# Two layers of graph attention on eight cores: one normalisation of pair 2 rewritten with a weight tile, and a new order on every engine

## The chip, the cores and the metric

The kernel runs on all 8 cores of one Trainium2 chip. Each core works on its own 8 graphs and they exchange nothing. The metric is the device time of the slowest core in microseconds, as a median over runs.

## The reference

64 graphs of 128 nodes with 256 features go through two layers. All graphs share one adjacency matrix.

```
x = LN(x + L0(x))            # LN: mean and variance over the features, no weights
L0(x):  q, k, v = x Wq', x Wk', x Wv'
        rel = adj' * (q k')
        rel / norm(rel over the last axis) @ v
x = LN(x + L1(x))
L1(x):  8 heads of 32: o = softmax(q k' / sqrt(32), masked by adj) v
        o = o @ w_proj + b_proj
        o + (LN(o) * gamma + beta)
```

The inputs, the outputs and all sums are in float32.

## The kernel before

A core's 8 graphs are 4 pairs (p = 0 to 3; s = 0, 1 is the graph in its pair), and a bank of PSUM holds one 128x512 result of a pair. Layer 0 uses Wq'Wk as one matrix `m`. Per pair it goes: `project_u` (x times m), `values0`, `relations`, the mask (`mask_relations`), `transpose_relations` with `sum_squares` for the norm, `layer0_out`, `add_layer0`, `statistics0`, `mean_variance0`, GpSimd's power for the reciprocal deviation (`x1_deviation`), and `make_x1`. Layer 1 goes: `transpose_x1`, `queries`, `keys`, `values`, `scores` (32 small matmuls; for pair 3 one `scores_last` a graph), `maxes` on VectorE, `exps` on ScalarE, `inverses` on VectorE, `normalise` on GpSimd, `transpose_probs` on TensorE, `take_pT` (a copy back to SBUF), `attend`, `project_both`. Scores, maxes, exps, normalise, transposes and copies are done in four quarters a pair, (p, q). A product that needs full accuracy is done as `split_product`: every operand is a rounded part "hi" and a remainder "lo", and three passes of two matmuls each are added; 12 such matmuls make one result of a pair. The hi parts are casts or copies, the lo parts subtractions (line 511 on VectorE, 318 on GpSimd).

The end of a pair, for each graph: `statistics(1, p, s)` (595), `mean_variance` (599), `residual` (act = projected + x1b, line 661, where x1b is x1 + beta from `add_beta`), `centre_o` ((o - mean) * gamma in place, 670), `o_deviation` on GpSimd (372), `add_layer1` (times rstd, plus act, 677), `statistics(2, p, s)`, `mean_variance`, `y1_deviation` on GpSimd (372 and, where ScalarE makes x2, an offset in 392), `make_x2` (494 on ScalarE, 604 on VectorE for pair 3), and the store (305).

Every engine has its steps in an order written out by hand at the end of its block, and works through it in order. Each step begins with the waits on semaphores that it needs; on TensorE a step can carry more waits in brackets (`take_bank`), mostly for a bank of PSUM to be free. Loads are issued by SyncE from one queue, in the order w0, xT0, wv0T, xT1 with adj, xT2, x0, w_qkv, xT3, x1, vectors, x2, w_proj, bias, x3; the stores follow in a fixed order, each waiting for its half pair.

## Time and profile before

| what | us |
|---|---|
| median of 2 runs | 81.2 (81.04 to 81.36) |
| profiled execution, its own time | 81.14 |
| its span on the slowest core, core 2 | 79.3 |
| spans of the eight cores | 78.2 to 79.3 |
| TensorE busy | 69.8 |
| VectorE busy | 62.5 |
| ScalarE busy | 50.4 |
| GpSimd busy | 45.9 |

The span is from the first to the last instruction of a core; 1.84 us of the execution's own time lie around it. Starts are counted from the beginning of the span of core 2 unless another core is named. A duration in a timeline can be longer than the distance to the next instruction of the engine, since instructions overlap; where a step's pace matters, the distance is used.

### The profile page before, as it was taken

How to read it: one execution, taken by the hardware profiler on the slowest of the kernel's cores; microseconds unless marked ns; L12 is line 12 of the kernel's file. 1: busy time of each engine (PE TensorE's matmuls, PEld its weight loads, DVE VectorE, ACT ScalarE, POOL GpSimd, SP SyncE). 2: the span in 40 equal slices, each digit the busy share in tenths (PEclk: the TensorE clock that was granted, in tenths of full speed). 3: DMA queues.
4: the chain of work that ended last, by engine and by line, in shares of the span. 5: the costliest groups of instructions: out<-in, count | busy, mean ns of one | idle time of the engine just before them, and what ended most of it. 6: DMA issues, size and time to landing. Idle time of an engine off the chain costs nothing.

```text
span 79.3 us, 2053 instructions; the slowest of 8 cores (78.2 to 79.3 us)
## 1 busy us (share of the span) xinstructions
PE 69.8 (88%) x690; PEld 61.8 (78%) x690; DVE 62.5 (79%) x265; ACT 50.4 (63%) x190; POOL 45.9 (58%) x69
## 2 busy tenths in 40 slices
PE   6993899999999999999999999999999999995000
PEld 2380789999989989997999889989988999863000
DVE  0001478087989879997999999989998999999980
ACT  6001032663251425999999999999999999684300
POOL 0005910203603199957949249955999876977550
PEclk9999999999999999999999999999999999999975
DMA  0989999980000000000000000000000011003113
...
DMA packets 3222, 5.57 MB, mean 70 GB/s; under 512 B 363, under 2 KB 1387, under 8 KB 3212
## 3 DMA queue, kind: packets, MB, share of 16 engines
...
q8 instruction: 5, 0.08, 0.4%
q14 instruction: 5, 0.04, 0.2%
HBM read 4.40 MB, written 1.05 MB: 69 GB/s over the span
## 4 chain that ended last, share of the span: by engine, by line
PE 63%; DVE 10%; DMA 8%; ACT 7%; issue 4%; POOL 2%; SPq 1%; POOLq 1%; DVEq 0%
PE bank L726 28%; PE bank L896 10%; DMA xT_sb<-packed 8%; PE bank L716 8%; PE bank L904 5%; PE bank L873 5%; ACT prob L474 4%; PE bank L828 3%; PE bank L950 2%; DVE act L604 2%; DVE bank L563 2%; DVE stats_sb L570 2%; POOL rstd L372 2%; ACT x1T_hi L454 1%; DVE bank L670 1%
## 5 line engine op out<-in xcount | busy, mean ns | idle before, releaser
L474 ACT ACTIVATE prob<-bank,nmax 128x128 f32<-128x128 f32 x64 | 22.6, 386 | 0.6 <-DVE nmax L645 0.5
L405 POOL TENSOR_TENSOR prob<-prob,rinv 128x512 f32<-128x512 f32 x16 | 16.5, 1040 | 5.0 <-DVE rinv L651 4.7
L645 DVE CUSTOM_DVE_ANT_0 bank<-bank,mask_sb 128x128 f32<-128x128 f32 x64 | 16.3, 324 | 0.4 <-PE bank L873 0.4
L372 POOL TENSOR_TENSOR rstd<-mean_var,mhalf_c 128x1 f32<-128x1 f32 (+1 forms) x20 | 11.4, 578 | 8.3 <-DVE mean_var L578 6.1
L474 ACT ACTIVATION_READ_ACCUMULATOR prob<-bank,nmax 128x1 f32 x64 | 14.4, 225 | 0.0
L481 ACT COPY prob<-bank 128x512 f32<-128x512 f32 x16 | 9.1, 605 | 1.0 <-PE bank L896 0.7
L896 PE MATMUL bank<-ident,prob 128*128 128x128 f32 x64 | 9.2, 277 | 0.0
L366 POOL TENSOR_TENSOR rnorm<-ssq,mhalf_c 128x2 f32<-128x2 f32 x4 | 3.4, 839 | 10.1 <-ACT bank L449 10.1
L645 DVE DVE_READ_ACCUMULATOR2_ANT nmax<- 128x1 f32 x64 | 9.1, 142 | 0.0
L896 PEld LDWEIGHTS bank<-ident,prob 128*128 128x128 f32 x64 | 7.1, 140 | 0.8 <-issue 0.2
L726 PE MATMUL bank<-x1T_hi,wqk_hi 128*128 128x256 f32 x32 | 7.0, 301 | 0.0
L726 PE MATMUL bank<-x1T_lo,wqk_hi 128*128 128x256 f32 x32 | 6.4, 283 | 0.0
L726 PE MATMUL bank<-x1T_hi,wqk_lo 128*128 128x256 f32 x32 | 6.4, 283 | 0.0
L604 DVE TENSOR_SCALAR act<-bank,mean_var,rstd 128x256 f32<-128x256 f32 x10 | 5.0, 540 | 1.3 <-POOL rstd L372 1.2
L563 DVE SCALAR_TENSOR_TENSOR bank<-bank,rnorm,act 128x256 f32<-128x256 f32 x8 | 3.5, 486 | 2.6 <-PE bank L828 2.6
L726 PEld LDWEIGHTS bank<-x1T_hi,wqk_hi 128*128 128x128 f32 x32 | 5.0, 191 | 0.3 <-issue 0.2
L399 POOL TENSOR_TENSOR x1b<-act,vectors 128x512 f32<-128x512 f32 x4 | 5.1, 1286 | 0.0
L873 PE MATMUL bank<-kT,qT 32*128 32x128 f32 x128 | 5.0, 286 | 0.1
L726 PEld LDWEIGHTS bank<-x1T_hi,wqk_lo 128*128 128x128 f32 x32 | 5.0, 191 | 0.0
L520 DVE COPY m_sb<-bank 128x256 f32<-128x256 f32 x1 | 0.4, 424 | 5.8 <-PE bank L761 5.8
L726 PEld LDWEIGHTS bank<-x1T_lo,wqk_hi 128*128 128x128 f32 x32 | 5.0, 191 | 0.0
L494 ACT ACTIVATE act<-act,offset,rstd 128x256 f32<-128x256 f32 x6 | 3.6, 602 | 2.1 <-POOL offset L392 2.1
...
## 6 DMA issues: line engine op xcount, KB each, us to landing
act<-packed SPq DMA_DIRECT2D x4, 256.0 KB, 10.0
...
xT_sb<-packed SPq DMA_DIRECT2D x3, 256.0 KB, 7.6
wqkv_sb<-packed SPq DMA_DIRECT2D x1, 768.0 KB, 9.8
w_sb<-packed SPq DMA_DIRECT2D x2, 256.0 KB, 3.2
...
wv0T_sb<-packed SPq DMA_DIRECT2D x1, 256.0 KB, 6.8
vectors<-packed SPq DMA_DIRECT2D x1, 256.0 KB, 9.9
```

The costliest lines, as they stand in the source:

```text
L372: nc.gpsimd.tensor_tensor(rstd[i][p][:, graphs], mean_var[i][p][:, graphs, 1], mhalf_c[:, graphs], ALU.pow).then_inc(rstd_done_, 1)
L399: nc.gpsimd.tensor_tensor(x1b[p][:], act[p][:], beta_bc.unsqueeze(1).to_broadcast([N, S, D]), ALU.add).then_inc(x1b_done, 1)
L405: nc.gpsimd.tensor_tensor(rows, rows, in_quarter(rinv, p, q).unsqueeze(len(rows.shape) - 1).to_broadcast(rows.shape), ALU.mult).then_inc(p ...
L474: last = nc.scalar.activation(prob[p][:, r, j], score_of(p, s, c, r), ACT.Exp, bias=nmax[p][:, r, j:j + 1], scale=-1.0, accum_out=rsum[p][ ...
L481: nc.scalar.copy(in_quarter(prob, p, q), transposed(p, q)).then_inc(pT_by_scalar, 1)
L563: last = nc.vector.scalar_tensor_tensor(layer0(p, s), layer0(p, s), rnorm[p][:, s:s + 1], act[p][:, s], ALU.mult, ALU.add)
L604: return nc.vector.tensor_scalar(act[p][:, s], y, mean_var[i][p][:, s, 0:1], rstd[i][p][:, s:s + 1], ALU.subtract, ALU.mult)
L645: last = nc.vector.tensor_tensor_reduce(out=score, in0=score, in1=mask_sb[:], scale=1.0, scalar=LARGEST, op0=ALU.add, op1=ALU.min, accum_o ...
L716: last = nc.tensor.matmul(out_, l, r, start=(c == 0), stop=(c == C - 1))
L726: last = nc.tensor.matmul(out_, l, r, start=(start and n == 0 and c == 0), stop=(stop and n == 2 and c == C - 1))
L873: last = nc.tensor.matmul(score_of(p, s, c, r), qT[p][rows, c, s], kT[p][rows, c, s], start=True, stop=True)
L896: last = nc.tensor.transpose(bank[pT_bank[p][q]][:, n * N:(n + 1) * N], prob[p][:, r, s * C + c], ident[:])
```

## The change

Pair 2's two graphs (`WEIGHTED`) no longer go through `residual`, `centre_o` and `add_layer1` as three VectorE passes. A weight tile gamma * rstd + 1 is written into `act`, for graph 0 by GpSimd and for graph 1 by ScalarE; then VectorE makes (o - mean) * weight in place (`scale_o`), and adds x1b (`add_layer1`). So `act[2]` is written by `weight` and read by `scale_o` where it was written by `residual`.

The order is new on all five engines, as are the banks of PSUM. Copies and splits change engines: `take_m(0)`, the casts of xT1, xT3 and `take_queries(1)`, `take_keys(2)`, `take_queries(3)`, `take_values(1)` go from VectorE to ScalarE; `take_v0(0)`, `take_u(2)`, `take_keys(1)` and two of the sixteen `take_pT`, (0,1) and (1,3), from ScalarE to VectorE; the remainders of xT1 and xT3 from VectorE to GpSimd; `split_wv1_hi` and `split_wp_hi` from GpSimd to ScalarE, `split_wv1_lo` and `split_bias_lo` from GpSimd to VectorE. The moved functions keep their bodies. GpSimd's `constants` goes ahead of its splits of m. The two stores of pair 0 change places. The diff, cut to its core (of the replaced orders the listing above has the old ones):

```diff
@@ -114,30 +114,31 @@
...
+        last_oT_bank = (4, 6)
+        last_pr_bank = (4, 6)
+        score_bank = ((1, 2, 5, 6), (7, 3, 0, 6), (4, 1, 0, 2))
+        pT_bank = ((6, 6, 1, 5), (4, 1, 2, 6), (4, 6, 6, 0), (4, 3, 6, 1))
+        last_score_bank = ((6, 7, 3, 5), (4, 7, 3, 5))
...
+        VECTOR_TAKES_PT = ((0, 1), (1, 3))
...
+        WEIGHTED = ((2, 0), (2, 1))
...
+        weight_done = {at: sem(f"weight{at[0]}{at[1]}_done") for at in WEIGHTED}
+        scaled_done = {at: sem(f"scaled{at[0]}{at[1]}_done") for at in WEIGHTED}
...
+        def nth_unweighted(p, s):
+            return sum((q, s) not in WEIGHTED for q in range(p + 1))
...
-            for p, s in ((0, 1), (0, 0), (1, 0), (1, 1), (2, 0), (2, 1), (3, 0), (3, 1)):
+            for p, s in ((0, 0), (0, 1), (1, 0), (1, 1), (2, 0), (2, 1), (3, 0), (3, 1)):
...
+            def weight(p, s):
+                pool.wait_ge(x1b_done, p + 1)
+                pool.wait_ge(rstd_done[1][s], p + 1)
+                nc.gpsimd.tensor_scalar(act[p][:, s], gamma_bc, rstd[1][p][:, s:s + 1], 1.0, ALU.mult, ALU.add).then_inc(weight_done[p, s], 1)
...
+            constants(); split_m_hi(); split_m_lo(); split_xT_lo(1); relation_norm(0); x1_deviation(0)
+            split_xT_lo(3); relation_norm(1); relation_norm(2); x1_deviation(1); x1_deviation(2); add_beta(0)
+            normalise(0, 3); relation_norm(3); normalise(0, 2); add_beta(1); x1_deviation(3); normalise(0, 0)
+            normalise(0, 1); normalise(1, 3); split_wp_lo(); add_beta(2); add_beta(3); normalise(1, 2)
+            normalise(1, 0); normalise(1, 1); normalise(2, 3); normalise(2, 1); normalise(2, 0); o_deviation(0, 0)
+            normalise(2, 2); o_deviation(0, 1); y1_deviation(0, 0); normalise(3, 1); normalise(3, 0)
+            y1_deviation(0, 1); o_deviation(1, 0); o_deviation(1, 1); normalise(3, 3); normalise(3, 2)
+            o_deviation(2, 0); weight(2, 0); o_deviation(2, 1); y1_deviation(1, 0); y1_deviation(1, 1)
...
+            def weight(p, s):
+                scalar.wait_ge(x1b_done, p + 1)
+                scalar.wait_ge(rstd_done[1][s], p + 1)
+                nc.scalar.activation(act[p][:, s], gamma_bc, ACT.Identity, bias=1.0, scale=rstd[1][p][:, s:s + 1]).then_inc(weight_done[p, s], 1)
+            take_m(0); take_m(1); split_xT_hi(1); split_xT_hi(2); split_wv1_hi(); sum_squares(0); take_u(1)
+            split_xT_hi(3); split_wqk_hi(); split_bias_hi(); take_v0(1); sum_squares(1); split_x1T_hi(0)
+            sum_squares(2); take_keys(0); take_queries(0); take_u(3); split_x1T_hi(1); exps(0, 2); exps(0, 3)
+            take_queries(1); split_wp_hi(); split_x1T_hi(2); sum_squares(3); exps(0, 0); take_pT(0, 3); exps(0, 1)
+            take_pT(0, 2); exps(1, 3); exps(1, 2); split_x1T_hi(3); take_keys(2); take_pT(0, 0); exps(1, 1)
+            exps(1, 0); exps(2, 2); exps(2, 1); take_queries(3); split_oT_hi(0); exps(2, 3); exps(2, 0)
+            take_pT(1, 2); take_values(1); exps(3, 1); take_pT(1, 0); take_pT(1, 1); exps(3, 0); take_pT(2, 0)
+            split_oT_hi(1); take_pT(2, 1); make_x2(0, 0); take_values(2); take_pT(2, 2); take_pT(2, 3); exps(3, 3)
+            split_oT_hi(2); make_x2(0, 1); exps(3, 2); take_values(3); take_pT(3, 1); take_pT(3, 0); take_pT(3, 3)
+            take_pT(3, 2); take_last_oT(0); weight(2, 1); take_last_oT(1); make_x2(1, 0); make_x2(1, 1)
...
+            def take_pT(p, q):
+                dve.wait_ge(pT_made[q], p + 1)
+                nc.vector.tensor_copy(in_quarter(prob, p, q), transposed(p, q)).then_inc(pT_by_vector, 1)
...
-                dve.wait_ge(residual_done[s], p + 1)
+                dve.wait_ge(residual_done[s], nth_unweighted(p, s))
+            def scale_o(p, s):
+                dve.wait_ge(mean_var_done[1][s], p + 1)
+                dve.wait_ge(weight_done[p, s], 1)
+                nc.vector.scalar_tensor_tensor(projected(p, s), projected(p, s), mean_var[1][p][:, s, 0:1],
+                                               act[p][:, s], ALU.subtract, ALU.mult).then_inc(scaled_done[p, s], 1)
+                if (p, s) in WEIGHTED:
+                    dve.wait_ge(scaled_done[p, s], 1)
+                    dve.wait_ge(x1b_done, p + 1)
+                    nc.vector.tensor_tensor(y1_at(p, s), projected(p, s), x1b[p][:, s], ALU.add).then_inc(y1_done[s], 1)
+                    return
-                dve.wait_ge(og_done[s], p + 1)
+                dve.wait_ge(og_done[s], nth_unweighted(p, s))
+            split_wv0_hi(); split_wv0_lo(); take_u(0); take_v0(0); mask_relations(0); split_xT_lo(2); split_wv1_lo()
+            add_layer0(0); make_mask(); mask_relations(1); statistics0(0); mean_variance0(0); take_u(2); make_x1(0)
+            split_wqk_lo(); take_v0(2); mask_relations(2); split_x1T_lo(0); split_bias_lo(); add_layer0(1)
+            statistics0(1); mean_variance0(1); add_layer0(2); statistics0(2); mean_variance0(2); make_x1(1)
+            make_x1(2); maxes(0, 2); split_x1T_lo(1); maxes(0, 3); maxes(0, 1); mask_relations(3); take_v0(3)
+            inverses(0, 3); inverses(0, 2); maxes(0, 0); split_x1T_lo(2); take_keys(1); add_layer0(3)
+            statistics0(3); maxes(1, 3); mean_variance0(3); maxes(1, 2); inverses(0, 0); make_x1(3); inverses(0, 1)
+            take_queries(2); maxes(1, 1); inverses(1, 3); split_x1T_lo(3); maxes(1, 0); take_values(0)
+            inverses(1, 2); maxes(2, 2); maxes(2, 1); take_pT(0, 1); inverses(1, 1); maxes(2, 0); inverses(1, 0)
+            inverses(2, 2); maxes(2, 3); take_keys(3); take_pT(1, 3); split_oT_lo(0); inverses(2, 3); inverses(2, 1)
+            maxes(3, 1); maxes(3, 0); inverses(2, 0); statistics(1, 0, 1); statistics(1, 0, 0)
+            mean_variance(1, 0, 1); mean_variance(1, 0, 0); residual(0, 0); residual(0, 1); centre_o(0, 0)
+            add_layer1(0, 0); centre_o(0, 1); statistics(2, 0, 0); mean_variance(2, 0, 0); inverses(3, 0)
+            add_layer1(0, 1); inverses(3, 1); split_oT_lo(1); maxes(3, 3); statistics(2, 0, 1); maxes(3, 2)
+            mean_variance(2, 0, 1); statistics(1, 1, 1); statistics(1, 1, 0); residual(1, 0); mean_variance(1, 1, 0)
+            mean_variance(1, 1, 1); centre_o(1, 0); split_oT_lo(2); residual(1, 1); inverses(3, 3); add_layer1(1, 0)
+            centre_o(1, 1); inverses(3, 2); add_layer1(1, 1); statistics(2, 1, 0); statistics(1, 2, 0)
+            mean_variance(1, 2, 0); mean_variance(2, 1, 0); statistics(2, 1, 1); statistics(1, 2, 1)
+            mean_variance(1, 2, 1); scale_o(2, 0); mean_variance(2, 1, 1); add_layer1(2, 0); statistics(2, 2, 0)
+            scale_o(2, 1); mean_variance(2, 2, 0); add_layer1(2, 1); statistics(1, 3, 0); statistics(2, 2, 1)
+            mean_variance(1, 3, 0); residual(3, 0); mean_variance(2, 2, 1); statistics(1, 3, 1); centre_o(3, 0)
+            mean_variance(1, 3, 1); residual(3, 1); add_layer1(3, 0); centre_o(3, 1); statistics(2, 3, 0)
+            add_layer1(3, 1); mean_variance(2, 3, 0); statistics(2, 3, 1); mean_variance(2, 3, 1); make_x2(3, 0)
+            make_x2(3, 1)
...
+            relations(0); project_u(1); transpose_relations(0); layer0_out(0); values0(1); relations(1)
+            project_u(2, (ssq_done, 1)); values0(2, (relm_done, 2)); transpose_relations(1, (v0_taken[1], 1))
+            relations(2); transpose_x1(0); layer0_out(1, (ssq_done, 2)); transpose_relations(2); layer0_out(2)
+            queries(0, (x1T_lo_done, 1)); keys(0, (ssq_done, 3)); project_u(3); scores(0); transpose_x1(1)
+            values0(3, (u_taken[3], 1)); relations(3, (x1_done, 3)); queries(1, (x1T_lo_done, 2))
+            transpose_x1(2, (exp_done[2], 1)); transpose_relations(3); keys(1); layer0_out(3, (q_taken[1], 1))
+            transpose_probs(0, 3, (x1T_lo_done, 3)); scores(1, (ssq_done, 4))
+            transpose_probs(0, 2, (exp_done[0], 1)); queries(2, pT_taken[0, 3]); keys(2, pT_taken[0, 2])
+            transpose_x1(3); transpose_probs(0, 0, (exp_done[3], 2)); values(0, (q_taken[2], 1))
+            scores(2, (x1T_lo_done, 4), (exp_done[2], 2), (exp_done[1], 1)); transpose_probs(0, 1, pT_taken[0, 0])
+            queries(3, (exp_done[1], 2)); keys(3, (exp_done[0], 2)); attend(0, (exp_done[2], 3))
+            transpose_probs(1, 3); values(1, (exp_done[1], 3)); scores_last(0, pT_taken[1, 3])
+            transpose_probs(1, 2, (exp_done[3], 3)); project_both(0, (oT_lo_done, 1))
+            transpose_probs(1, 0, (exp_done[0], 3)); transpose_probs(1, 1, (v1_taken[1], 1))
+            values(2, pT_taken[1, 2]); transpose_probs(2, 0, pT_taken[1, 0]); attend(1)
+            transpose_probs(2, 1, (exp_done[0], 4)); scores_last(1, pT_taken[2, 0], (exp_done[1], 4))
+            transpose_probs(2, 3, (y1_done[1], 1)); transpose_probs(2, 2, pT_taken[2, 1])
+            project_both(1, (oT_lo_done, 2)); attend(2); values(3); project_both(2, (oT_lo_done, 3))
+            transpose_probs(3, 1, (exp_done[3], 4)); transpose_probs(3, 0, (exp_done[2], 4))
+            transpose_probs(3, 3, (y1_done[1], 2)); transpose_probs(3, 2, (v1_taken[3], 1)); attend_last(0)
+            attend_last(1); project_last(0, (last_oT_taken[0], 1)); project_last(1, (last_oT_taken[1], 1))
```

## Rows read from the trace of the kernel before

**Rows 1.** The profile page, its first line.
```profile
span 79.3 us, 2053 instructions; the slowest of 8 cores (78.2 to 79.3 us)
```

**Rows 2.** Busy time by stretch: from:to, length, each engine's busy us (instructions), clock, DMA.
```profile
45.00:55.00 10.00, 9.89 (x138) 9.26 (x138) 9.61 (x62) 9.81 (x48) 6.54 (x7) 1.00 0.02 5
55.00:65.00 10.00, 10.00 (x141) 8.97 (x140) 9.65 (x49) 9.76 (x36) 9.32 (x14) 1.00 0.04 13
65.00:72.60 7.60, 7.36 (x76) 6.05 (x74) 7.41 (x28) 5.71 (x18) 5.97 (x12) 1.00 0.13 42
72.60:79.30 6.70, 0.00 (x0) 0.00 (x0) 4.45 (x13) 1.20 (x2) 2.93 (x6) 0.78 0.27 93
```

**Rows 3.** TensorE's timeline: start us, us, what, count, idle before.
```profile
8.29 2.00 PE L716 MATMUL bank<-xT_sb,m_sb 128*128 128x256 f32 x8 [1.69 <-DMA xT_sb<-packed]
...
23.75 0.59 PE L726 MATMUL bank<-x1T_hi,wqk_hi 128*128 128x256 f32 x2
...
71.50 1.03 PE L950 MATMUL bank<-wproj_sb,last_oT 128*128 128x256 f32 x4
```

**Rows 4.** The chain that ended last: start us, us, what.
```profile
33.66 1.40 ACT prob L474 x8
...
36.15 1.13 PE bank L828 x4
...
39.40 4.32 PE bank L726 x36
...
45.13 1.17 PE bank L873 x32
```

**Rows 5.** VectorE's timeline, core 2.
```profile
8.93 0.99 DVE L528 CAST wv_hi<-wv0T_sb 128x512 fp32r<-128x512 f32 x1 [2.72 <-DMA wv0T_sb<-packed]
...
19.91 1.21 DVE L511 TENSOR_TENSOR wqk_lo<-wqkv_sb,wqk_hi 128x1024 fp32r<-128x1024 f32 x1
...
67.98 0.41 DVE L661 TENSOR_TENSOR act<-bank,x1b 128x256 f32<-128x256 f32 x1
...
72.57 0.43 DVE L595 BATCH_NORM_STATS2 stats_sb<-bank 128x6 f32<-128x256 f32 x1
...
76.05 1.15 DVE L604 TENSOR_SCALAR act<-bank,mean_var,rstd 128x256 f32<-128x256 f32 x2
```

**Rows 6.** VectorE's timeline, core 5.
```profile
8.45 2.16 DVE L528 CAST wv_hi<-wv0T_sb 128x512 fp32r<-128x512 f32 x1 [1.56 <-DMA wv0T_sb<-packed]
```

**Rows 7.** GpSimd's timeline, core 2.
```profile
20.42 1.25 POOL L366 TENSOR_TENSOR rnorm<-ssq,mhalf_c 128x2 f32<-128x2 f32 x1 [1.46 <-ACT bank L449]
23.99 0.69 POOL L366 TENSOR_TENSOR rnorm<-ssq,mhalf_c 128x2 f32<-128x2 f32 x1 [2.32 <-ACT bank L449]
...
31.24 1.30 POOL L318 TENSOR_TENSOR wv_lo<-wqkv_sb,wv_hi 128x512 fp32r<-128x512 f32 x1
...
70.72 0.27 POOL L392 TENSOR_SCALAR offset<-mean_var,rstd 128x1 f32<-128x1 f32 x1
```

**Rows 8.** ScalarE's timeline, core 2.
```profile
52.29 0.58 ACT L481 COPY prob<-bank 128x512 f32<-128x512 f32 x1
52.77 0.37 ACT L474 ACTIVATE prob<-bank,nmax 128x128 f32<-128x128 f32 x1
...
68.06 1.56 ACT L481 COPY prob<-bank 128x512 f32<-128x512 f32 x3 [0.69 <-PE bank L896]
...
71.02 0.60 ACT L494 ACTIVATE act<-act,offset,rstd 128x256 f32<-128x256 f32 x1 [0.22 <-POOL offset L392]
```

**Rows 9.** SyncE's timeline: the issue of two loads.
```profile
4.00 1.07 SPq L282 DMA_DIRECT2D wqkv_sb<-packed  x1
...
8.02 0.45 SPq L282 DMA_DIRECT2D wproj_sb<-packed  x1
```

**Rows 10.** DMA issues: count, KB each, median us from issue to landing.
```profile
wqkv_sb<-packed SPq DMA_DIRECT2D x1, 768.0 KB, 9.8
...
wproj_sb<-packed SPq DMA_DIRECT2D x1, 256.0 KB, 10.4
```

More of the change, by code:

```diff
@@ L678, in add_layer1 @@
                                                ALU.mult, ALU.add).then_inc(y1_done[s], 1)
-            take_m(0); split_wv0_hi(); take_u(0); split_xT_hi(1); split_xT_lo(1); split_xT_lo(2); mask_relations(0)
-            split_wv0_lo(); add_layer0(0); make_mask(); statistics0(0); mean_variance0(0); mask_relations(1)
-            make_x1(0); split_wqk_lo(); split_xT_hi(3); mask_relations(2); take_v0(2); split_x1T_lo(0)
-            split_xT_lo(3); add_layer0(1); statistics0(1); add_layer0(2); statistics0(2); mean_variance0(1)
@@ L684, in _ @@
-            mean_variance0(2); make_x1(1); make_x1(2); maxes(0, 1); maxes(0, 0); split_x1T_lo(1); maxes(0, 3)
-            inverses(0, 1); mask_relations(3); take_v0(3); maxes(0, 2); inverses(0, 0); split_x1T_lo(2)
-            take_queries(1); add_layer0(3); statistics0(3); inverses(0, 3); maxes(1, 0); maxes(1, 1)
-            mean_variance0(3); inverses(0, 2); maxes(1, 3); make_x1(3); take_keys(2); take_values(0)
-            take_queries(2); maxes(1, 2); inverses(1, 0); split_x1T_lo(3); inverses(1, 3); maxes(2, 3); maxes(2, 2)
@@ L953, in _ @@
             warm_up(); make_m(0, 0); make_m(0, 1); make_m(1, 0); make_m(1, 1); fill(); project_u(0); values0(0)
-            relations(0); project_u(1); transpose_relations(0); layer0_out(0); project_u(2); relations(1)
-            values0(1, (ssq_done, 1)); transpose_relations(1); relations(2); values0(2, (v0_taken[1], 1))
-            transpose_x1(0); layer0_out(1, (relm_done, 3)); transpose_relations(2, (v0_taken[2], 1))
-            layer0_out(2, (ssq_done, 2)); keys(0, (x1T_lo_done, 1)); queries(0); project_u(3, (k_taken[0], 1))
@@ L958, in _ @@
-            scores(0, (ssq_done, 3)); transpose_x1(1, (u_taken[3], 1)); relations(3); transpose_x1(2); values0(3)
-            keys(1, (exp_done[1], 1)); transpose_relations(3); queries(1); layer0_out(3, (ssq_done, 4))
-            transpose_probs(0, 1, (x1T_lo_done, 3)); scores(1, (exp_done[0], 1))
-            transpose_probs(0, 0, (exp_done[2], 1)); keys(2, (exp_done[3], 1)); values(0, pT_taken[0, 0])
-            queries(2, (exp_done[0], 2)); transpose_probs(0, 2, (exp_done[1], 2)); transpose_x1(3, (k_taken[2], 1))
@@ L963, in _ @@
-            transpose_probs(0, 3, (v1_taken[0], 1)); scores(2, (exp_done[3], 2), pT_taken[0, 1]); attend(0)
-            queries(3, (x1T_lo_done, 4)); keys(3, (exp_done[2], 2)); values(1, (exp_done[3], 3))
-            transpose_probs(1, 0, (k_taken[3], 1)); scores_last(0, (oT_lo_done, 1), (exp_done[2], 3))
-            transpose_probs(1, 1, (exp_done[0], 3)); project_both(0, pT_taken[1, 0])
-            transpose_probs(1, 2, (v1_taken[1], 1)); transpose_probs(1, 3, pT_taken[1, 1])
-            values(2, (exp_done[1], 3)); transpose_probs(2, 3, (exp_done[0], 4)); attend(1); transpose_probs(2, 1)
@@ L969, in _ @@
-            transpose_probs(2, 2, (v1_taken[2], 1)); scores_last(1, (y1_done[0], 1), (exp_done[1], 4))
-            transpose_probs(2, 0, pT_taken[2, 1]); project_both(1, pT_taken[2, 3]); attend(2); values(3)
-            transpose_probs(3, 0, (exp_done[3], 4)); project_both(2, (oT_lo_done, 3))
-            transpose_probs(3, 1, pT_taken[3, 0]); transpose_probs(3, 3, (v1_taken[3], 1))
-            transpose_probs(3, 2, (y1_done[1], 2)); attend_last(0); attend_last(1); project_last(0)
-            project_last(1, (y1_done[1], 3))
+            relations(0); project_u(1); transpose_relations(0); layer0_out(0); values0(1); relations(1)
```

105 lines of the change are left out of this document (32 added, 73 removed).

## The prediction

> **What bounds the kernel now.** I read the windows first. TensorE is busy 9.89 of 10 us from 45 to 55, 10.00 of 10 to 65 and 7.36 of 7.6 to 72.6, and not at all in the last 6.7 us [rows 2]. Its timeline then gives two fixed points: it begins its gapless work at 8.29, after 1.69 us idle for the load of xT0, and the last row of matmuls starts at 71.50 [rows 3]. So the 79.3 us [rows 1] are 8.29 in front, 64.3 of TensorE to its end at 72.55 (71.50 + 1.03, rounded), and 6.75 behind. VectorE is nearly as full (9.61, 9.65 and 7.41), and ScalarE too from 45 to 65 (9.81 and 9.76) [rows 2], but the three wait for each other only within a few tenths. The tail is VectorE's: from the statistics of pair 3's second graph at 72.57 to its last x2, 76.05 + 1.15 = 77.20 [rows 5], then the store and the end, 2.1 us.
>
> The change leaves all three parts as they are in kind. The load of xT0 keeps its place, TensorE gets the same matmuls, and after TensorE's end VectorE has the same thirteen passes in nearly the same order. It can win only waits of TensorE, and lose by new ones. So I walked the new order from 8.29 to the end, engine by engine, with the paces of the trace: 12 matmuls of a split product 1.44 (4.32 / 3), 32 of scores 1.17, a quarter of exps 1.40 (1.38 where quarters follow each other) [rows 4], a copy on ScalarE 0.48 (52.77 - 52.29) [rows 8], a subtraction on GpSimd 1.30 [rows 7]. What follows are the places where the walk ended within 0.5 us of a wait.
>
> **The first 24 us.** GpSimd's constants fill idle time ahead of m. ScalarE takes both halves of m, the second as late as before. The load of w_qkv lands at 4.00 + 9.8 = 13.8 [rows 9, 10]; its cast, now at the head of ScalarE's queue before `sum_squares(0)`, ends at 14.4, and that step could not start before 14.6 anyway. Cost nothing; were the load 0.5 late, sum_squares, the norm and x1 of pair 0 would be 0.3 late, still under their cover below. The remainder of xT1, on GpSimd, takes 1.30 [rows 7] and is ready at 11.9, before its use at 12.7.
>
> `take_u(2)` is now ahead of `make_x1(0)` on VectorE. It can start at 19.05, when project_u(2) ends (in the slot of 12 matmuls that values0(1) has in the old order), and takes 0.7, so x1(0) is done at 20.65, not 20.0. Then the remainder wqk_lo takes 1.2 [rows 5], v0(2) 0.6 and the mask of pair 2 0.4: 22.85. TensorE wants that mask at 22.65. Wait 0.2. The remainder of x1T(0) follows at 23.45, and the first product of layer 1 starts at 23.85, where before it was 23.75 [rows 3]. Loss 0.1.
>
> Two things can make it more. GpSimd has `split_xT_lo(3)` from 19.6 to 20.9, when VectorE wants to start wqk_lo, which also reads two tiles of SBUF. The trace shows what such pairs do: GpSimd's power took 1.25 at 20.42 while VectorE ran wqk_lo (19.91 to 21.12), and 0.69 at 23.99 [rows 5, 7]; VectorE's cast wv0_hi took 0.99 on core 2 and 2.16 on core 5 beside GpSimd's work [rows 5, 6]. Bounds for the place: 0 (VectorE is first) and 1.3 (a whole subtraction); I take 0.25, from 20.65 to 20.9. Total loss to here 0.35. In return the constants no longer lie beside wv0_hi, which helps core 5 alone, not the slowest core.
>
> The Trainium skill, SBUF — State Buffer, "Who interferes with whom", says that a VectorE instruction with two SBUF inputs contends with a GpSimd instruction that reads SBUF, and whoever is first holds the other up wholly. By that rule the 0.25 stands, since it is the rest of the GpSimd instruction; without it the loss to here would be 0.1. The stretched power in rows 7 agrees (1.25 against 0.69).
>
> The second is bias. `split_bias_hi` now stands on ScalarE before `take_v0(1)`, `sum_squares(1)` and the cast of x1T(0), and waits for the last load but one. w_proj, just ahead of it, lands at 8.02 + 10.4 = 18.4 [rows 9, 10]; I put bias between 18.4 and 19.4. Then v0(1) is taken at 19.5 to 20.5, and TensorE's `transpose_relations(1)` wants it at 20.4. Cost 0 to 0.1; I take 0.
>
> **24 to 45 us.** VectorE is relieved of the remainder of xT3 and the cast, so x1 of pair 2 comes at 29.7 where it came at 30.1. Before, `layer0_out(3)` waited for `sum_squares(3)` (ScalarE ends it at 36.10; TensorE goes on at 36.15 [rows 4], after some 0.3 idle, and with a first result some 0.2 late). Now its gate is `take_queries(1)`, done at 34.3, while TensorE comes at 35.9. Gain 0.4. Two more small waits, of scores(2) at 45.13 [rows 4] and between attend(1) and scores_last(1), 0.2 each, I find gone: x1T_lo(3) is ready at 44.0 and TensorE comes at 44.6; the copies before attend(1) are all taken by 57.
>
> **45 to 72 us.** ScalarE has three copies more (keys 2, queries 3, values 1) and two less (the quarters taken by VectorE): net 0.48, but it starts this stretch 0.6 earlier, as the bias cast and a wait are behind it. Tight places, ready against wanted: exps(1,1) 45.1 and 45.9 for queries(3); exps(2,2) 47.9 and VectorE's take_pT(0,1) 48.2, both against 48.8, for attend(0); take_pT(1,3) 51.6 against 51.8 for scores_last(0); oT_lo(2) 64.7 against 64.8 for project_both(2). The last two have no cover to speak of: I take 0.2 lost for them. Bounds are 0 and 0.7 (each late by a copy of ScalarE or VectorE less the 0.1 to 0.2 of cover). Before attend_last(1) TensorE waits for the last copies of prob as before (three back to back, 1.56 [rows 8]), the same here: ScalarE takes the same four at the end.
>
> **The weight tile itself.** It removes one pass in three, 2 x 0.41 [rows 5], from VectorE between 67 and 71. VectorE was 0.2 short of full there [rows 2], and keeps pace with TensorE either way, so the end sees nothing of it; without it the earlier order would put some 0.8 on VectorE's way to 72.57. Its costs: on GpSimd no row shows this form; between 0.27 (a 128x1 of line 392) and 1.30 (a subtraction of 128x512) [rows 7] I take 0.5, and it is done at 68.5, with o_deviation(2,1) behind it at 69.0. On ScalarE the nearest is make_x2, 0.60 [rows 8]: it waits for that 69.0, sits before `take_last_oT(1)`, and ends at 69.95, when attend_last(1) is just finishing. Last_oT(1) is wanted at 70.8 and ready at 70.4. At 1.30 for GpSimd's tile the copy would be ready at 71.2: loss 0.4, kept for the range.
>
> **The sum.** Lost 0.35 and 0.2, won 0.4 and 0.2 + 0.2: TensorE ends 0.25 earlier, and the tail begins as much earlier. Tail itself 0. The profiled execution's 81.14 less 0.25 is 80.9. Its own time is 0.06 under the median of 81.2, which I neglect. Forecast 80.9, its own range 80.4 to 81.3.
>
> **Rivals.**
> 1. Every wait I named goes and none comes: 0.8 won and nothing lost, and as much again hidden in matmul rows that I could not name. 79.6 to 80.3, say 80.1. For it speaks that the walk finds cover at most handoffs; against it that TensorE's visible idle time in 45 to 72.6 is only 0.35 [rows 2].
> 2. GpSimd and VectorE block each other in earnest (the side above 81.2). The place is split_xT_lo(3) beside wqk_lo: if GpSimd holds VectorE for a whole 1.3, the mask, x1T_lo(0) and layer 1 come that much later, and TensorE has no other work in its order. 80.9 + 1.05 = 81.95. It decides against the old kernel from 0.55 of blocking on. The same skill section gives no more than the rest of the instruction in progress; rows 6, with 2.16, speak for more.
> 3. ScalarE becomes the bound from 37 to 66. If the lead of 0.6 is not there (bias late, say), the 0.48 more meets every gate above: 0.5 to 0.9 later, 81.6.
> 4. The weight tile does what it says and the rest cancels: no change, 81.2. It differs from my forecast by 0.3 only.
> 5. Over 2%, 1.6 us, either way. Faster would need twice all the waits that I can name; slower needs a wait that I overlooked, in an order with some 60 bracketed waits.
>
> **Chances.** Forecast 0.42; rival 4 0.16; rival 1 0.15; rival 2 0.10; rival 3 0.07; rival 5 0.10 (0.04 faster, 0.06 slower), with 0.02 of rival 1's lower end and 0.02 of rival 2's upper beyond 2% too. Range 79.7 to 82.1, which leaves out rival 5 and the ends of 1 and 2. Faster by over 2% 0.06, within 2% (about what a measurement of this kernel can tell from no change) 0.86, slower 0.08.
>
> **What would show it.** From TensorE's first product at xT0 to its last row, 63.2 us before (71.50 - 8.29), should be 62.7 to 63.2; compare this and not the span, as the landing of xT0 moves by over a microsecond between cores. Layer 1's first product should start 15.6 to 15.9 after it (15.46 before). VectorE's passes of lines `scale_o` and `add_layer1` for pair 2 should be 4 of about 0.45. If wqk_lo starts right after make_x1(0), my 0.25 was wrong; if ScalarE shows idle time on the bias load over 0.5 before take_v0(1), rival 3 is on. Last row after 63.5: the forecast is wrong, and the first handoff whose idle time is over 0.5 names the cause. The tail from the last row to the span's end should stay at 7.8 (79.3 - 71.5); if it shrinks, the weight tile was worth something that I denied.

## The result, and the profile after

| what | before | after |
|---|---|---|
| median, us | 81.2 | 81.49 (81.1 to 89.52, 43 runs) |
| profiled execution, us | 81.14 | 81.35 |
| span of the slowest core | 79.3 (core 2) | 79.6 (core 3) |
| ratio to before, with its 95% interval | | 1.0044 [1.0028, 1.006] |

A few runs near 89 us fell into a disturbed state of the chip and are left out of every ratio. The changed kernel is 0.4% slower, some 0.36 us, where the forecast had it 0.3 us faster: inside the range of 79.7 to 82.1, outside the forecast's own of 80.4 to 81.3, and on the other side of no change. The page's first line and the chain of waits of core 3:

```profile
span 79.6 us, 2054 instructions; the slowest of 8 cores (78.7 to 79.6 us)
```

```profile
3.98 10.46 DMA wqkv_sb<-packed
14.47 0.62 ACT wv_hi L425
15.09 0.58 ACT bank L455 x4
15.73 0.72 POOL rnorm L358
16.54 0.88 DVE bank L578 x2
17.56 0.42 DVE relm L569
17.98 0.68 DVE stats_sb L585 x2
19.10 0.71 POOL rstd L364
19.84 0.99 DVE act L619 x2
20.83 1.29 DVE wqk_lo L524
22.12 0.51 DVE v_sb L559
22.65 0.42 DVE relm L569
23.11 0.44 PE bank L852 x2
...
68.91 0.49 POOL act L391
```

The chain starts at the load of w_qkv, runs through the cast that the change put at the head of ScalarE's queue (L425) to `sum_squares(0)` (L455) and `add_layer0(0)` (L578), through the mask of pair 1 (`mask_relations`, L569), which now stands there, and through pair 0's statistics (L585) and `make_x1(0)` (L619) to the transpose of pair 2's relations (L852). At the end GpSimd's weight tile (L391) stands in it. The forecast had costed the cast and the tile at nothing and had not seen the mask. What each of them costs, the chain of one core does not say.

The windows of core 3, answering to [rows 2], and TensorE's timeline, answering to [rows 3]:

```profile
45.00:55.00 10.00, 10.00 (x135) 9.26 (x128) 9.68 (x62) 10.00 (x53) 8.57 (x8) 1.00 0.02 4
55.00:65.00 10.00, 10.00 (x141) 8.96 (x139) 9.31 (x40) 9.65 (x36) 7.75 (x12) 1.00 0.05 16
65.00:72.70 7.70, 7.21 (x74) 5.98 (x73) 6.79 (x25) 6.20 (x19) 6.08 (x13) 1.00 0.10 34
```

```profile
7.97 1.99 PE L748 MATMUL bank<-xT_sb,m_sb 128*128 128x256 f32 x8 [0.45 <-DMA xT_sb<-packed]
...
23.11 0.44 PE L852 MATMUL bank<-ident,relm 128*128 128x128 f32 x2 [0.31 <-DVE relm L569]
...
24.07 0.59 PE L758 MATMUL bank<-x1T_hi,wqk_hi 128*128 128x256 f32 x2
...
69.71 0.65 PE L936 MATMUL bank<-prob,v 128*32 128x128 f32 x16 [0.30 <-ACT prob L487]
...
71.49 1.03 PE L982 MATMUL bank<-wproj_sb,last_oT 128*128 128x256 f32 x4
```

TensorE is full from 45 to 65 (9.89 became 10.00) and VectorE has 0.6 us less to do behind 65 (6.79 of 7.7, where it was 7.41 of 7.6); the same order without the tiles (e1 below, core 3) has 7.52 of 7.7. So the passes that the tile was to save are saved. But layer 1's first product comes 16.10 us after the first product at xT0 (24.07 - 7.97; before 15.46), and from there the last row comes after 47.42 (before 47.75, [rows 3]). From first product to last row it is 63.52 (before 63.21).

One core of one execution is little to go by, so the rest is read from a ledger: the same fixed points on each of the eight cores of the profiled execution, from the TensorE and VectorE timelines, and the median of the eight. The stretches are: (1) from the first product at xT0 to project_u(1); (2) from there to layer 1's first product; (3) to the last row of matmuls; (4) to the start of the last x2. Columns behind them: the ratio to the kernel before with its interval.

```
kernel                        (1)    (2)    (3)    (4)   ratio
before                        4.37  11.09  47.77  4.55
after                         4.57  11.63  47.42  4.79  1.0044 [1.0028, 1.006]
e1_no_weight                  4.52  11.62  47.43  4.70  1.0029 [0.9999, 1.0059]
e2_wv1_back                   4.64  11.62  47.42  4.70  1.003  [0.9999, 1.0061]
e3_mask_late                  4.57  11.36  47.42  4.79  1.004  [1.0016, 1.0065]
e4_wv1_mask                   4.86  11.18  47.41  4.70  0.9981 [0.996, 1.0003]
e5_bias_back                  4.73  11.62  47.42  4.70  1.0042 [1.0019, 1.0065]
e6_old_order_weight           4.37  11.09  48.48  4.55  1.0071 [1.0043, 1.01]
e7_xT1_vector                 4.38  11.62  47.41  4.70  1.0028 [1.0003, 1.0052]
e8_best                       4.46  11.18  47.41  4.59  0.991  [0.9868, 0.9951]
e9_old_weight_bank            4.95  11.09  47.77  5.15  1.0086 [1.0052, 1.012]
e10_best_no_weight            4.44  11.18  47.41  4.67  0.9944 [0.9923, 0.9966]
e11_best_again                4.37  11.18  47.41  4.59  0.9936 [0.9912, 0.996]
e12_ssq_gate                  4.37  11.63  47.79  4.79  1.0108 [1.0059, 1.0156]
```

Stretches 2 to 4 repeat within 0.05 us on the cores that wait for no load; stretch 1 scatters with the landing of xT1 (4.34 to 4.96 over the cores before, 4.33 to 5.33 in the later kernels, the old order among them), so its 0.20 can't be put down to the change. The rest of the ledger says: +0.54 in stretch 2, -0.35 in stretch 3, +0.24 in the tail, together +0.43, against a measured 0.36.

Where the 0.54 is made. VectorE of core 2 in the kernel before:

```profile
16.13 0.88 DVE L563 SCALAR_TENSOR_TENSOR bank<-bank,rnorm,act 128x256 f32<-128x256 f32 x2 [2.17 <-PE bank L828]
16.93 0.22 DVE L515 TENSOR_SCALAR mask_sb<-xT_adj_sb 128x128 f32<-128x128 f32 x1
17.06 0.76 DVE L570 BATCH_NORM_STATS2 stats_sb<-bank 128x6 f32<-128x256 f32 x2
...
18.10 0.38 DVE L554 TENSOR_TENSOR relm<-bank,xT_adj_sb 128x256 f32<-128x256 f32 x1
```

and of core 3 in the changed kernel:

```profile
16.54 0.88 DVE L578 SCALAR_TENSOR_TENSOR bank<-bank,rnorm,act 128x256 f32<-128x256 f32 x2 [0.73 <-POOL rnorm L358]
17.33 0.22 DVE L528 TENSOR_SCALAR mask_sb<-xT_adj_sb 128x128 f32<-128x128 f32 x1
17.56 0.42 DVE L569 TENSOR_TENSOR relm<-bank,xT_adj_sb 128x256 f32<-128x256 f32 x1
17.90 0.75 DVE L585 BATCH_NORM_STATS2 stats_sb<-bank 128x6 f32<-128x256 f32 x2
18.76 0.27 DVE L593 BATCH_NORM_AGGREGATE mean_var<-stats_sb 128x2 f32<-128x9 f32 x2
...
19.84 0.99 DVE L619 TENSOR_SCALAR act<-bank,mean_var,rstd 128x256 f32<-128x256 f32 x2 [0.15 <-POOL rstd L364]
20.75 1.37 DVE L524 TENSOR_TENSOR wqk_lo<-wqkv_sb,wqk_hi 128x1024 fp32r<-128x1024 f32 x1
```

The mask of pair 1 (`relm`) now stands ahead of statistics0(0). On core 3 it costs its 0.34 (17.90 - 17.56); on core 2 it first waits, for TensorE's relations:

```profile
17.05 0.42 DVE L569 TENSOR_TENSOR relm<-bank,xT_adj_sb 128x256 f32<-128x256 f32 x1 [0.64 <-PE bank L748]
```

From add_layer0(0) to the statistics there are 1.36 us on core 3 (17.90 - 16.54) and 2.00 on core 2, where it was 0.93 on core 2 before. Core 3 has less of this wait because it lost time earlier, to the load, on ScalarE:

```profile
14.47 0.62 ACT L425 CAST wv_hi<-wqkv_sb 128x512 fp32r<-128x512 f32 x1 [2.80 <-DMA wqkv_sb<-packed]
14.99 0.26 ACT L455 ACTIVATE bank<-bank 128x128 f32<-128x128 f32 x1
```

These are two waits in parallel ahead of the same step, the statistics, and the experiments had to take them apart.

Behind them GpSimd's subtraction of xT3 overlaps the start of VectorE's wqk_lo (20.75 above) by 0.30. GpSimd of core 3:

```profile
19.77 1.28 POOL L324 TENSOR_TENSOR xT_lo<-xT_sb,xT_hi 128x512 fp32r<-128x512 f32 x1
21.37 1.30 POOL L358 TENSOR_TENSOR rnorm<-ssq,mhalf_c 128x2 f32<-128x2 f32 x1 [0.33 <-ACT bank L455]
```

### The profile page after: what moved, and what is told of

The parts are those of the page before. It is cut to its first block, busy times and chain, and to the rows that moved or that the text cites. A ratio compares the mean times of both kernels' runs of the same rounds, so it can differ in the third digit from the quotient of the medians.

```text
span 79.6 us, 2054 instructions; the slowest of 8 cores (78.7 to 79.6 us)
## 1 busy us (share of the span) xinstructions
PE 70.7 (89%) x690; PEld 62.6 (79%) x690; DVE 62.6 (79%) x261; ACT 52.2 (66%) x195; POOL 45.3 (57%) x68
## 4 chain that ended last, share of the span: by engine, by line
PE 50%; DVE 17%; DMA 13%; issue 6%; POOL 4%; SPq 4%; ACT 1%; POOLq 1%; DVEq 0%
PE bank L758 27%; DMA wqkv_sb<-packed 13%; PE bank L928 8%; PE bank L905 6%; SPq L288 4%; PE bank L936 3%; POOL rstd L364 2%; PE bank L860 2%; DVE stats_sb L610 2%; DVE bank L689 2%; PE bank L870 2%; DVE act L619 2%; DVE wqk_lo L524 2%; DVE mean_var L614 1%; DVE act L680 1%
## 5 line engine op out<-in xcount | busy, mean ns | idle before, releaser
L480 ACT ACTIVATE prob<-bank,nmax 128x128 f32<-128x128 f32 x64 | 23.7, 498 | 0.3 <-DVE nmax L660 0.3
L480 ACT ACTIVATION_READ_ACCUMULATOR prob<-bank,nmax 128x1 f32 x64 | 19.2, 337 | 0.0
L543 DVE CAST wv_hi<-wv0T_sb 128x512 fp32r<-128x512 f32 x1 | 0.9, 869 | 9.0 <-DMA wv0T_sb<-packed 9.0
L619 DVE TENSOR_SCALAR act<-bank,mean_var,rstd 128x256 f32<-128x256 f32 x10 | 4.9, 534 | 0.3 <-POOL rstd L364 0.2
L936 PE MATMUL bank<-prob,v 128*32 128x128 f32 x128 | 4.5, 276 | 0.3 <-ACT prob L487 0.3
L905 PEld LDWEIGHTS bank<-kT,qT 32*128 32x128 f32 x128 | 4.0, 186 | 0.7 <-issue 0.3
```

Of the source, the lines that this page charges most:

```text
L480: last = nc.scalar.activation(prob[p][:, r, j], score_of(p, s, c, r), ACT.Exp, bias=nmax[p][:, r, j:j + 1], scale=-1.0, accum_out=rsum[p][ ...
L619: return nc.vector.tensor_scalar(act[p][:, s], y, mean_var[i][p][:, s, 0:1], rstd[i][p][:, s:s + 1], ALU.subtract, ALU.mult)
L905: last = nc.tensor.matmul(score_of(p, s, c, r), qT[p][rows, c, s], kT[p][rows, c, s], start=True, stop=True)
L936: last = nc.tensor.matmul(o[HD * r:HD * (r + 1), c * N:(c + 1) * N], v1[p][:, s, h * HD:(h + 1) * HD], prob[p][:, r, s * C + c], start=Tru ...
```

## The experiments

Each was timed in rounds beside the kernel before; the numbers are in the ledger above. Lines with "-" in a diff are the changed kernel's, in e6 those of the kernel before, in e9 those of e6.

**e1: no weight tile.** Pair 2 goes through its three old passes, in the new order.

```diff
-        WEIGHTED = ((2, 0), (2, 1))
+        WEIGHTED = ()
-            mean_variance(1, 2, 1); scale_o(2, 0); mean_variance(2, 1, 1); add_layer1(2, 0); ...
+            residual(2, 0); mean_variance(1, 2, 1); residual(2, 1); centre_o(2, 0); mean_variance(2, 1, 1)
+            centre_o(2, 1); add_layer1(2, 0); ...
```

> The changed kernel with pair 2's end in the three old VectorE passes (residual, centre_o, add_layer1), all else of the new order kept. In the changed kernel's trace VectorE waited 0.79 us for GpSimd's weight tile, and the stretch from the last row of matmuls to the start of the last x2 was 4.79 us against 4.55 before. Theory (the wait for the tile costs the tail): the three passes cost VectorE 0.8 us more but no wait of 0.8, so the stretch goes back to 4.5 to 4.65 and the time is 0.1 to 0.3 under the changed kernel, ratio to the kernel before 1.001 to 1.003. Rival (the tile saves what it was meant to): VectorE is full, the stretch becomes 5.2 or more and the ratio 1.008 or more. Third (the tail is set by neither): stretch 4.8, ratio 1.004.

Stretches 2 and 3 stay as in the changed kernel, the tail is 4.70 instead of 4.79. So all but 0.09 of the slowdown isn't the tile's, and a pass saved out of three is not seen at the end either. The two ratios (1.0029, 1.0044) are not told apart by their intervals.

**e2: w_qkv's cast off the head of ScalarE's queue.** Cast and remainder go back to GpSimd, behind `x1_deviation(2)`.

```diff
-            take_m(0); take_m(1); split_xT_hi(1); split_xT_hi(2); split_wv1_hi(); sum_squares(0); take_u(1)
+            take_m(0); take_m(1); split_xT_hi(1); split_xT_hi(2); sum_squares(0); take_u(1)
-            ... mask_relations(0); split_xT_lo(2); split_wv1_lo()
+            ... mask_relations(0); split_xT_lo(2)
```

> The changed kernel with both splits of wv1 back on GpSimd (hi after x1_deviation(2), lo after add_beta(0)), so that ScalarE's sum_squares(0) no longer stands behind the load of w_qkv. Theory A (the wait for w_qkv at the head of ScalarE's queue delays layer 0): layer 1's first product starts 15.5 to 15.7 us after TensorE's first product at xT0, not 16.0 to 16.7, ratio 0.998 to 1.001. Theory B (VectorE's mask_relations(1), which now stands ahead of statistics0(0) and waits for TensorE, sets that time): add_layer0(0) is earlier but the mask's wait for TensorE grows by as much; 15.9 to 16.2, ratio 1.002 to 1.004.

Nothing: 11.62, where the changed kernel has 11.63. With ScalarE early, VectorE waits at `mask_relations(1)` instead, 0.63 or 0.64 on every core, and the mask starts 1.63 to 1.65 behind add_layer0(0).

**e3: that mask behind the statistics.** The load stays where it is.

```diff
-            add_layer0(0); make_mask(); mask_relations(1); statistics0(0); mean_variance0(0); take_u(2); make_x1(0)
+            add_layer0(0); statistics0(0); mean_variance0(0); make_mask(); mask_relations(1); make_x1(0); take_u(2)
```

> The changed kernel with VectorE's make_mask and mask_relations(1) behind mean_variance0(0), as in the old order, and make_x1(0) ahead of take_u(2); w_qkv still at the head of ScalarE's queue. Theory A: the statistics follow add_layer0 at once, which itself is late by the load: 15.7 to 16.1 us from the first product to layer 1's first, ratio 1.001 to 1.003. Theory B: the whole loss of this stretch was the mask, 15.4 to 15.6, ratio 0.998 to 1.000.

Stretch 2 is 11.36 in the median, but 11.17 to 11.88 over the cores, the late ones being those on which w_qkv lands late. A part of it, and no change of the time beyond its interval. The edit also puts `take_u(2)` back behind `make_x1(0)`; in the changed kernel VectorE still waits 0.15 for GpSimd's deviation behind that copy (19.84 above), so it is not the copy that this edit frees.

**e4: both.**

> Both of the last two edits. Theory C (each hides the other: the load and the mask stand in parallel ahead of the statistics): neither alone gives much, both together give the whole loss back, 15.4 to 15.6 us to layer 1's first product on all cores and a ratio of 0.996 to 1.000, under both single edits by 0.002 or more. If A or B alone is right, this is no better than the one edit that worked.

Now 11.18 (11.42 and 11.58 on two cores, by the bias load). VectorE of core 2:

```profile
15.88 0.88 DVE L587 SCALAR_TENSOR_TENSOR bank<-bank,rnorm,act 128x256 f32<-128x256 f32 x2 [2.80 <-PE bank L869]
16.80 0.76 DVE L594 BATCH_NORM_STATS2 stats_sb<-bank 128x6 f32<-128x256 f32 x2
...
17.84 0.18 DVE L537 TENSOR_SCALAR mask_sb<-xT_adj_sb 128x128 f32<-128x128 f32 x1
17.94 0.42 DVE L578 TENSOR_TENSOR relm<-bank,xT_adj_sb 128x256 f32<-128x256 f32 x1
...
20.26 1.22 DVE L533 TENSOR_TENSOR wqk_lo<-wqkv_sb,wqk_hi 128x1024 fp32r<-128x1024 f32 x1
```

The statistics come 0.92 after add_layer0(0), and the ratio goes from 1.0044 to 0.9981, some 0.5 us: the 0.45 of stretch 2 and 0.09 of the tail. Alone the edits gave 0 and 0.27. That is the mark of two waits in parallel. Read the other way: with the load out of the way the mask alone costs 0.44 (11.62 against 11.18), and with the mask out of the way the load alone costs 0.18 in the median (11.36 against 11.18) and up to 0.70 on a core (11.88). Part of the 0.44 is wqk_lo, which takes 1.21 or 1.22 on every core here and in e3, since GpSimd's subtraction is over when it starts, and 1.37 or 1.38 on every core of the changed kernel. The last 0.09 of the 0.54 (11.18 against 11.09 before) stays open.

**e5: the bias splits back** to their old places: cast behind `take_u(3)` on ScalarE, remainder at the end of GpSimd's first steps.

> The changed kernel with split_bias_hi later on ScalarE (just before split_x1T_hi(1)) and split_bias_lo on GpSimd behind add_beta(0), so that take_v0(1) no longer stands behind the load of bias. I measure in the trace from project_u(1)'s first matmul to layer 1's first product: before 11.09 on all cores, changed kernel 11.63 on six cores, 11.72 and 12.12 on two. Theory (the load of bias costs only the cores where it lands late): 11.6 on all eight cores and none above 11.65, the other stretches unchanged, ratio to the kernel before 1.002 to 1.004, under the changed kernel by at most 0.002. Rival (it costs every core): 11.4 or less everywhere.

On core 4 of the changed kernel the bias load holds ScalarE up, and then TensorE:

```profile
19.45 0.62 ACT L429 CAST bias_hi<-bias_rows 33x512 fp32r<-33x512 f32 x1 [1.94 <-DMA bias_rows<-packed]
19.98 0.57 ACT L445 COPY v_sb<-bank 128x512 f32<-128x512 f32 x1
```

```profile
20.60 0.44 PE L852 MATMUL bank<-ident,relm 128*128 128x128 f32 x2 [0.48 <-ACT v_sb L445]
```

With the splits back all cores have 11.60 to 11.66, where cores 1 and 4 had 11.72 and 12.12. The median of the eight and the time don't move. ScalarE waits for the bias on all eight cores of the changed kernel (1.10 to 1.94 before the cast), but on six of them that wait is covered.

**e6: the tile alone.** The kernel before with the weight tiles for pair 2 and its old order around them; the bank plan is the old one too.

```diff
-            normalise(3, 2); y1_deviation(1, 0); o_deviation(2, 0); o_deviation(2, 1); y1_deviation(1, 1)
+            normalise(3, 2); o_deviation(2, 0); weight(2, 0); o_deviation(2, 1); y1_deviation(1, 0); y1_deviation(1, 1)
-            ... take_last_oT(0); make_x2(1, 0); take_last_oT(1); make_x2(1, 1)
+            ... take_last_oT(0); weight(2, 1); take_last_oT(1); make_x2(1, 0); make_x2(1, 1)
```

(VectorE: the two residuals go, `scale_o` takes the place of `centre_o`, and pair 2's graphs are worked off one after the other.)

> The kernel before with only the weight tiles of pair 2 added: GpSimd makes graph 0's behind o_deviation(2, 0), ScalarE graph 1's between the last two copies of oT; scale_o in place of residual and centre_o; no other step moved but o_deviation(2, s) ahead of y1_deviation(1, 0). Theory (the tile's two passes save VectorE nothing that the end sees, and its wait takes what is saved): TensorE's stretches as before (47.77 from layer 1's first product to the last row), tail 4.55 to 4.75, ratio 1.000 to 1.003. Rival (the tile helps in the order it was taken from): tail 4.4 or less, ratio 0.998 or less.

Stretch 3 grew by 0.71, which no theory had. TensorE of core 6, and VectorE of the same core:

```profile
69.46 1.03 PE L981 MATMUL bank<-wproj_sb,last_oT 128*128 128x256 f32 x4
70.93 0.39 PE L979 MATMUL bank<-bias_split,bias_signs 128*128 128x256 f32 x1 [0.44 <-DVE act L703]
```

```profile
68.61 0.49 DVE L695 SCALAR_TENSOR_TENSOR bank<-bank,mean_var,act 128x256 f32<-128x256 f32 x1 [0.85 <-POOL act L405]
...
70.45 0.42 DVE L703 TENSOR_TENSOR act<-bank,x1b 128x256 f32<-128x256 f32 x1
```

`project_last(1)` goes to the bank that holds pair 2's projection, and so waits for pair 2's last add. VectorE reaches that add late: with the three passes it had `residual` to do while the deviation was on its way; with the tile it has nothing and stands idle for 0.85, more than the two residuals took of its time (0.32 and 0.30 from their start to the next instruction's, core 6 of the kernel before).

**e9: e6 with that bank wait gone.** `project_last(1)` takes the bank of its own attention result.

```diff
-        last_pr_bank = (5, 0)
+        last_pr_bank = (5, 3)
-            project_last(1, (y1_done[1], 3))
+            project_last(1, (last_oT_taken[1], 1))
```

> The kernel before with the weight tiles for pair 2, as in the run of the old order with the tiles, but the last product of pair 3 goes to the bank of its own attention result (3) instead of pair 2's projected bank (0), and so waits for the copy of that result and no longer for pair 2's second add. Theory A (the 0.71 that the tiles cost there was TensorE waiting 0.44 for that bank, plus the slower clocked or later rows behind it): the stretch from layer 1's first product to the last row comes back from 48.48 to 47.77 or 47.65, the tail stays 4.55 to 4.70, ratio 0.999 to 1.002 to the kernel before. Theory B (it is VectorE, late by 0.8 for the tile, that keeps everything back): the stretch comes back but the tail grows by the same, 5.0 to 5.3, ratio 1.005 to 1.009. Theory C (with the bank free the pass saved shows at last): tail 3.9 to 4.2, ratio 0.993 to 0.997.

Theory B: stretch 3 is back at 47.77, and the tail has grown to 5.15. The statistics of pair 3 start 0.91 after the last row (71.33 on core 6, last row 70.42), where before they started 0.08 after it. So in the old order the tile, with pair 2's passes in this sequence, costs 0.6 to 0.7 whichever engine is made to wait, by VectorE's idle time and by passes that now depend on each other (core 6 of e9):

```profile
68.59 0.49 DVE L695 SCALAR_TENSOR_TENSOR bank<-bank,mean_var,act 128x256 f32<-128x256 f32 x1 [0.85 <-POOL act L405]
68.99 0.18 DVE L617 BATCH_NORM_AGGREGATE mean_var<-stats_sb 128x2 f32<-128x9 f32 x1
69.11 0.42 DVE L703 TENSOR_TENSOR act<-bank,x1b 128x256 f32<-128x256 f32 x1
```

A product and the add that takes its result are 0.52 apart here (68.59, 69.11), with a short aggregate between them. In the new order pair 2's first statistics stand 4.37 ahead of the last row of matmuls, where they stood 3.88 ahead, so there is room for the idle time; that this is why the tile costs less there was not tried, and neither was another sequence of pair 2's passes in the old order.

**e7: the remainder of xT1 back on VectorE.**

```diff
-            constants(); split_m_hi(); split_m_lo(); split_xT_lo(1); relation_norm(0); x1_deviation(0)
+            constants(); split_m_hi(); split_m_lo(); relation_norm(0); x1_deviation(0)
-            split_wv0_hi(); split_wv0_lo(); take_u(0); take_v0(0); ...
+            split_wv0_hi(); split_wv0_lo(); take_u(0); split_xT_lo(1); take_v0(0); ...
```

> The changed kernel with the remainder of xT1 on VectorE again (behind take_u(0)), its cast still on ScalarE. Theory (GpSimd's 1.28 us between the landing of xT1 and project_u(1) costs 0.2 on the median core, more where xT0 lands early and xT1 late): from the first product at xT0 to project_u(1) 4.35 to 4.5 us on the median core, not 4.57, and on no core over 4.8; the rest unchanged; ratio 1.001 to 1.004. Rival (the load of xT1 itself is late in those cores): the stretch stays at 4.5 to 5.3.

Stretch 1 was 4.38 on the median core and 4.58 at most. On a core where xT1 landed late the 1.27 us on GpSimd can be seen (core 6 of the changed kernel):

```profile
12.00 0.47 PE L758 MATMUL bank<-xT_hi,m_hi 128*128 128x256 f32 x2 [0.18 <-POOL xT_lo L324]
```

But e12 has that step on GpSimd and the same 4.37, and e9, in the old order, has 4.95. A loss of up to 0.2 on some cores fits; the ratios (1.0028 and 1.0044) don't tell it from none.

**e12: one wait put back.** `layer0_out(3)` again waits for `sum_squares(3)`, as in the kernel before.

```diff
-            transpose_x1(2, (exp_done[2], 1)); transpose_relations(3); keys(1); layer0_out(3, (q_taken[1], 1))
+            ... layer0_out(3, (q_taken[1], 1), (ssq_done, 4))
```

> The changed kernel with one wait more: layer0_out(3) on TensorE waits for sum_squares(3) again, as in the kernel before (12.40 us behind layer 1's first product there, 12.03 in the changed kernel). Theory A (this wait is the gain between 24 and 45 us): layer0_out(3) is at 12.40 again, the stretch from layer 1's first product to the last row goes from 47.42 to 47.7 to 47.8, ratio 1.007 to 1.010. Rival (the new order has cover behind it and the 0.37 is given back before the end): the stretch stays at 47.4 to 47.5, ratio 1.003 to 1.005.

Theory A: stretch 3 goes from 47.42 to 47.79, and `layer0_out(3)` stands 12.40 us behind layer 1's first product, as before; in the changed kernel 12.02. The ratio is 1.0108. So this one wait is the net gain of the middle, and it is not given back later.

**e8, e11: the repairs together.** e4, e5 and e7, and in the tail the statistics of pair 2's x ahead of those of pair 3; tiles, banks and the rest of the new order as in the changed kernel.

```diff
-            ... add_layer1(2, 1); statistics(1, 3, 0); statistics(2, 2, 1)
-            mean_variance(1, 3, 0); residual(3, 0); mean_variance(2, 2, 1); ...
+            ... add_layer1(2, 1); statistics(2, 2, 1); statistics(1, 3, 0)
+            mean_variance(2, 2, 1); residual(3, 0); mean_variance(1, 3, 0); ...
```

> All the edits on the changed kernel together, with the weight tiles kept: wv1 split by GpSimd, the mask of pair 1 behind the statistics, bias later, xT1's remainder on VectorE, and in the tail statistics(2, 2, 1) ahead of statistics(1, 3, 0). Theory (the losses are these five and they add up, while the gain of 0.35 in the middle stays): first product to project_u(1) 4.4, from there to layer 1 11.1 to 11.2 on all cores, then 47.42, then a tail of 4.55 to 4.6; together 0.3 us under the kernel before, ratio 0.994 to 0.998. Rival (something else of the new order costs, or the loads set the slowest core anyway): ratio 0.999 or more.

> The repaired version once more, since the sum of its stretches (67.64 against 67.78 before) gives 0.14 us and its ratio of 0.991 gives 0.7. If the stretches are right: ratio 0.996 to 1.000. If the first ratio was right: 0.987 to 0.995.

Faster than both kernels: 0.991 (from three runs) and 0.9936 (from seven), with overlapping intervals; the second has a median of 80.29 us beside 80.84 for the kernel before. The stretches give 0.14 to 0.23 of these 0.5 us. The spans of the cores in the runs behind e11's ratio divide them: the median core is 0.37 shorter (78.06, before 78.43) and the slowest lies 0.44 behind the median where it lay 0.57 behind. So the greater part is on the median core, and some 0.14 of it is in none of the four stretches as profiled; that part stays open.

**e10: e11 without the tiles**, as e1 is without them.

> The version with all repairs, but pair 2 with the old three passes and no tiles. Theory A (the tiles are worth nothing at the end, as the weightless version of the changed kernel showed): the four stretches are those of the repaired version within 0.1 (4.46, 11.18, 47.41, 4.59), ratio to the kernel before 0.990 to 0.998, and within 0.3% of the run beside it. Rival (with the waits of layer 0 gone VectorE has no slack behind 66 us and the pass is missed): tail 4.9 or more, 0.4% slower than the run beside it.

Tail 4.67 against 4.59, ratio 0.9944 against 0.9936 in the same rounds. By the tail the tile is worth 0.08 us where nothing else is in the way; the times (intervals of 0.2% either way) don't tell it from nothing. What makes the good version fast is the order.

## Why the prediction was wrong, step by step

- **w_qkv on the head of ScalarE's queue: "Cost nothing".** Failed. It landed at 14.44 (3.98 + 10.46) on core 3, 0.6 behind the sum of [rows 9, 10], which were those of core 2 before: sum_squares(0) started 6.93 after the first product in the median, before 6.30. The cover of 0.2 was known, and a load that is 0.5 late was even put in words, "still under their cover below". That cover is not there: with the mask out of the way the load costs 0.18 in the median and up to 0.70 on a core. In the changed kernel as it stands it adds nothing in the median, since the mask is as late (e2).
- **A step never costed: `mask_relations(1)` ahead of `statistics0(0)`.** The walk found `take_u(2)` ahead of `make_x1(0)` and not this move three steps earlier. It is the greater cause: statistics 2.00 us after add_layer0(0), not 0.93, where the load is early, and 0.44 by itself (e2 against e4). e2, e3 and e4 show the two together to be 0.45 of the 0.54.
- **take_u(2), 0.1.** It costs nothing at that place. From the statistics to x1(0) it takes 1.94 us on core 3 (19.84 - 17.90) and took 1.94 before; the copy fills the wait for the deviation.
- **GpSimd blocks wqk_lo, 0.25.** Mis-sized, and wrong by the test that the prediction set: wqk_lo starts right behind make_x1(0) (20.75, and 19.84 + 0.99 = 20.83). But it is 0.16 longer than before (1.37 against 1.21, [rows 5]), on every core, beside a subtraction of GpSimd that had 0.30 to go, and as short as before where that subtraction is over (e3, e4). By the Trainium skill, SBUF — State Buffer, "Who interferes with whom", the one that comes second waits for the whole of the rest, which would be 0.30 here. For VectorE coming second that is too much, and the measured 0.16 decides; for GpSimd coming second it fits: its power started at 21.37, while wqk_lo ran to some 22.05, and took 1.30 instead of 0.70.
- **Bias, 0 to 0.1.** True but for core 4, where TensorE waits 0.48. The sign that was set for rival 3, over 0.5 of idle time on this load, was there on all eight cores (1.10 to 1.94) without its cost: it did not tell the two apart.
- **Won between 24 and 45 us, 0.4 + 0.2 + 0.2, lost 0.2 later.** The 0.4 was right (12.40 to 12.02, and e12). Of the other 0.4 only 0.1 was there: `scores_last(0)` stands 0.47 earlier, and so does everything up to `attend_last(0)`. The 0.2 lost was 0.12, but at another place: TensorE idles 0.30 before attend_last(1), where it was 0.17, for ScalarE's four copies in a row (2.05; three took 1.56, [rows 8]). Net 0.35 against 0.6.
- **The weight tile, 0.** Right in kind, as e1 and e10 show, and its GpSimd time was right (0.48 for 0.5). "The tail 0" was not: +0.24. In the changed kernel the tile is done at 69.39, not 68.5, and VectorE stands idle 0.79 for it. 0.09 is a gap on GpSimd (below), 0.11 the order of the last statistics (4.70 to 4.59), the remaining 0.04 stays open. And the bounds for it were too kind: alone in the old order it costs 0.6 to 0.7, which nobody had priced, since the price was taken from the passes and not from what they had filled.
- **The sum.** Forecast -0.25 (0.35 lost ahead of layer 1, 0.6 won net behind it, tail 0); in the same three terms the runs give +0.54, -0.35 and +0.24. So no single term turned the sign: 0.19, 0.25 and 0.24 were missing in the three, and in the first the 0.35 was largely made of other causes than the 0.54. Of the rivals, "no change" is the nearest in time, but not in kind, since its terms did not cancel at zero; rival 3's bound on ScalarE from 37 us on did not come, since stretch 3 became shorter (47.42 against 47.77) although the bias landed late. What the prediction set as its own refutation happened as written: last row after 63.5 (63.52). Its rule that the first idle time over 0.5 names the cause leads to the load of w_qkv (2.80), and taking that away alone gained nothing (e2); the second one, 0.64 at the mask, is the greater cause.
